# Batch 0's scans ahead of batch 3's step sizes in a Mamba, mixture-of-experts and attention kernel

**Trace summary.** The page is one execution under the profiler, slowest core; times in us unless marked ns, Lnnn a source line. Parts: engine busy times, 40 slices in busy tenths (PEclk is TensorE's granted clock), DMA queues, the critical chain, the costliest instruction groups (busy, mean ns, idle before and its releaser), DMA issues.

```text
span 568.6 us, 8045 instructions
## 1 busy us (share of the span) xinstructions
PE 516.3 (91%) x2712; PEld 233.2 (41%) x2712; DVE 463.8 (82%) x661; ACT 338.7 (60%) x495; POOL 310.2 (55%) x336
## 2 busy tenths in 40 slices
PE   2998757999999999999999998998979999999985
PEld 1533112333333333333333333565555665656643
DVE  6397396899999999999999998787878868778721
ACT  2438778865575675676477630452147776767772
POOL 2000026699799997989979997459641211112110
PEclk9999658999999999999999999999999999999997
DMA  8321690453642535444341313739533314233000
GB/s 260 129 77 51 204 356 25 150 175 120 231 149 97 180 104 192 148 147 151 134 162 56 111 55 74 152 121 183 200 114 86 87 48 104 69 83 79 14 22 18
DMA packets 46974, 69.93 MB, mean 123 GB/s; under 512 B 5579, under 2 KB 23987, under 8 KB 46355
## 3 DMA queue, kind: packets, MB, share of 16 engines
q1 hardware_dynamic: 46774, 69.33, 39.3%
q0 software_dynamic: 160, 0.10, 0.1%
HBM read 57.09 MB, written 11.93 MB: 121 GB/s over the span
## 4 chain that ended last, share of the span: by engine, by line
PE 55%; DVE 19%; issue 14%; ACT 11%; DMA 1%; SPq 0%; DVEq 0%; ACTq 0%
PE bank L594 7%; PE bank L605 6%; PE bank L1200 6%; PE bank L618 6%; PE bank L1183 6%; DVE bank L812 5%; PE bank L1140 5%; PE bank L582 3%; DVE rowmax L1498 3%; PE bank L633 3%; PE bank L1115 2%; ACT dA L724 1%; ACT probs L1365 1%; DVE hid L1480 1%; DVE h L822 1%
## 5 line engine op out<-in xcount | busy, mean ns | idle before, releaser
L842 POOL TENSOR_TENSOR hC<-h,c_rep 128x1024 f32<-128x1024 f32 x64 | 151.1, 2361 | 98.4 <-DVE h L822 96.1
L822 DVE TENSOR_TENSOR_SCAN h<-dA,bank 128x1024 f32<-128x1024 f32 x64 | 146.3, 2286 | 5.1 <-issue 3.0
L1498 DVE TENSOR_REDUCE rowmax<-bank 128x1 f32<-128x384 f32 (+3 forms) x176 | 104.5, 635 | 27.5 <-PE bank L1140 27.1
L724 ACT ACTIVATE dA<-delta_rep,A 128x512 f32<-128x512 f32 (+1 forms) x128 | 81.9, 710 | 25.8 <-DVE h L822 25.6
L848 POOL TENSOR_TENSOR ffn_rows<-ffn_rows,w_rep 128x512 f32<-128x512 f32 x64 | 81.2, 1269 | 6.3 <-PE bank L618 6.3
L594 PE MATMUL bank<-xnP,gate_g 128*128 128x512 f32 x128 | 71.1, 639 | 10.8 <-ACT silu_g L734 10.7
L1365 ACT ACTIVATE probs<-bank 128x896 f32<-128x896 f32 x64 | 59.0, 921 | 36.4 <-PE bank L1183 35.3
L812 DVE TENSOR_TENSOR bank<-du_rep,bank 128x1024 f32<-128x1024 f32 x64 | 78.3, 1223 | 0.4 <-PE bank L582 0.4
L734 ACT ACTIVATE silu_g<-bank 128x512 f32<-128x512 f32 x68 | 38.8, 596 | 65.5 <-PE bank L594 65.3
L605 PE MATMUL bank<-xnP,gate_v 128*128 128x512 f32 x128 | 69.6, 627 | 5.9 <-DVE last_du L330 3.6
L618 PE MATMUL bank<-ffn_rows,down 128*128 128x512 f32 x128 | 68.5, 617 | 0.0
(11 more groups left out here) (172 smaller groups left out, 739.1 us busy)
## 6 DMA issues: line engine op xcount, KB each, us to landing
w_rep<-comb_dram SPq DMA_DIRECT2D x64, 256.0 KB, 3.1
delta_rep<-delta_dram SPq DMA_DIRECT2D x32, 256.0 KB, 3.9
du_rep<-du_dram SPq DMA_DIRECT2D x32, 256.0 KB, 3.6
c_rep<-c_dram SPq DMA_DIRECT2D x16, 256.0 KB, 3.4
q_rows<-q_stack SPq DMA_DIRECT2D x32, 96.0 KB
k_rows<-k_stack SPq DMA_DIRECT2D x32, 96.0 KB
q_free<-q_stack SPq DMA_DIRECT2D x32, 96.0 KB
q_stack<-qk_parts SPq DMA_DIRECT2D x4, 384.0 KB, 3.4
```

The lines of the kernel that those rows point to most:

```text
L724: ins = nc.scalar.activation(dA[:, n % A_SLOTS, g, g:], delta_rep[:, r % REP_SLOTS, g, g:], ACT.Exp, scale=scale)
L822: nc.vector.tensor_tensor_scan(row(h[:, n % 2]), row(dA[:, n % A_SLOTS]), row(bank[:, DBU:DBU + 2, :]), 0.0, ALU.mult, ALU.add).then_inc(s ...
L842: nc.gpsimd.tensor_tensor(hC[:, n % C_SLOTS], h[:, n % 2], c_rep[:, q, :].unsqueeze(1).to_broadcast([P, 2, SEQ]), ALU.mult).then_inc(hC_do ...
L1498: nc.vector.reduce_max(rowmax[:, t % 2, i, heads[0]:heads[-1] + 1], src, AX_X).then_inc(max_done, 1)
```

**Starting point.**

| | before |
|---|---|
| median of 3 runs | 570.54 us (566.68 to 571.3) |
| the profiled execution | 570.57 us, span 568.6 us |
| TensorE (PE) busy | 516.3 us, 91% of the span |
| VectorE (DVE) busy | 463.8 us, 82% |
| ScalarE (ACT) busy | 338.7 us, 60% |
| GpSimd (POOL) busy | 310.2 us, 55% |

**Computes.**

```python
xn = _layernorm(x)
# Mamba, 256 inner channels, 16 states
xi, res = split(xn @ W_in); u = silu(conv1d(xi) + conv_b)
delta_r, Bm, Cm = split(u @ W_x)
delta = softplus(delta_r @ W_dt + b_dt)          # the step sizes
deltaA = exp(delta[..., None] * A)               # the decays
dBu = delta[..., None] * Bm[:, :, None, :] * u[..., None]
h = deltaA_t * h + dBu_t                         # a scan over 512 positions
y_t = einsum('bdn,bn->bd', h, C_t)
y = (y + u * D) * silu(res)
# experts, 4 of 32 for each token, weight w_e
out = sum over e of w_e * ((silu(xn @ gate_e) * (xn @ value_e)) @ down_e) + shared expert
x = x + y @ W_out + out
```

**Modification.** Batch 3's step sizes are taken out of the end of `prepare` and put into `mix`: on TensorE its projection z comes after gate 0, on ScalarE its absolute value and exponential come after the decays of periods 0 and 1 and its logarithm in period 11, on VectorE its clamp comes after scan 0. Its sum and product (delta and du) go from VectorE to GpSimd, ahead of period 14 and of period 22, and its stores from the end of `prepare` to period 24 of the DMA queue's stream. Decays 2 to 7 run in a row, with silu 0 and 1 ahead of them and silu 2 to 7 behind. TensorE's order of periods 0 to 3 is written out, and VectorE makes the expert products 0 to 2 one period later. The loads of two weights of layer 1, which lie where batch 3's delta and du lay, go from period 16 to period 32. In the DMA queue the stores of C of batch 2 and of the experts' weights come ahead of the wait for batch 0's delta and du.

```diff
 DMA queue, prepare
         store_scan(0)
+        store_c(2)
+        sp.wait_ge(comb_ready, 1)
+        sp.dma_start(T["comb_dram"], combT[:]).then_inc(comb_out, 16)
         sp.wait_ge(delta_out[0], 16)
         sp.wait_ge(du_out[0], 16)
         for r in range(2):
             load_rows(sp, T, r, "delta")
             load_rows(sp, T, r, "du")
-        store_c(2)
-        sp.wait_ge(comb_ready, 1)
-        sp.dma_start(T["comb_dram"], combT[:]).then_inc(comb_out, 16)
...
-        for b in range(1, BATCH):
+        for b in range(1, BATCH - 1):
             store_scan(b)
+        T["store_last"] = lambda: store_scan(BATCH - 1)
 ScalarE, prepare
         absolute(2)
-        low_rank(3)
         exponential(2)
         logarithm(1)
+        low_rank(3)
         logarithm(2)
-        absolute(3)
-        exponential(3)
-        logarithm(3)
+        T["last_absolute"] = lambda: absolute(BATCH - 1)
+        T["last_exponential"] = lambda: exponential(BATCH - 1)
+        T["last_logarithm"] = lambda: logarithm(BATCH - 1)
 VectorE, prepare
         finish(1)
-        positive(3)
         finish(2)
-        finish(3)
+        T["last_positive"] = lambda: positive(BATCH - 1)
 TensorE, prepare
         b_and_c(BATCH - 1, False)
-        z(BATCH - 1)
+        T["last_z"] = lambda: z(BATCH - 1)
 DMA queue, mix
-            if n == N:
+            if n == N + 8:
+                T["store_last"]()
+            if n == 2 * N:
                 sp.wait_ge(T["delta_out"][BATCH - 1], 16)
                 sp.wait_ge(T["du_out"][BATCH - 1], 16)
                 sp.dma_start(T["w_int"][:], D["w_ffn"]).then_inc(T["wint_in"], 16)
                 sp.dma_start(T["w_o"][:], D["wo"]).then_inc(T["wo_in"], 16)
-            if n == 2 * N:
                 sp.wait_ge(y_done, HALVES)
 TensorE, mix
         spread_b(0)
         gate(0)
+        T["last_z"]()
+        gate(1)
         value(0)
-        gate(1)
+        spread_b(2)
         gate(2)
+        gate(3)
         value(1)
-        spread_b(2)
-        gate(3)
+        down(0)
+        value(2)
         gate(4)
-        for n in range(1, NN):
+        spread_b(4)
+        value(3)
+        gate(5)
+        gate(6)
+        sums(0)
+        down(1)
+        gate(7)
+        value(4)
+        for n in range(4, NN):
...
-            if n % 2 == 1 and n > 1:
+            if n % 2 == 1:
                 spread_b(n + 1)
 ScalarE, mix
         for n in range(2):
             decay(n)
-        for x in range(4):
+        T["last_absolute"]()
+        T["last_exponential"]()
+        for x in range(2):
             silu(x)
-        for n in range(2, 5):
+        for n in range(2, 8):
             decay(n)
-        for x in range(4, 6):
-            silu(x)
-        for n in range(5, 8):
-            decay(n)
-        for x in range(6, 8):
+        for x in range(2, 8):
             silu(x)
...
+            if n == N - 5:
+                T["last_logarithm"]()
 VectorE, mix
+        dve.wait_ge(T["u_ready"], BATCH)
...
             if n > 0:
                 dve.wait_ge(scan_done, n)
+            else:
+                dve.wait_ge(T["low_kept"], BATCH)
             (dBu of period n)
-            if i == 0 and n > 0:
+            if i == 0 and n > 0 or n == 3:
                 expert_hidden(x - 1)
             (scan n)
-            expert_hidden(x + 1 if n == NN - 1 else x)
+            if n == 0:
+                T["last_positive"]()
+            elif n < 3:
+                expert_hidden(x - 1)
+            else:
+                expert_hidden(x + 1 if n == NN - 1 else x)
 GpSimd, mix
+        def last_delta():
+            pool.wait_ge(T["zpos_done"], BATCH)
+            pool.wait_ge(T["softlog_ready"], BATCH)
+            nc.gpsimd.tensor_tensor(T["last_delta"][:], T["last_du"][:], T["last_delta"][:], ALU.add
+                                    ).then_inc(T["delta_ready"], 1)
+
+        def last_du():
+            pool.wait_ge(T["delta_ready"], BATCH)
+            pool.wait_ge(T["u_ready"], BATCH)
+            nc.gpsimd.tensor_tensor(T["last_du"][:], T["last_delta"][:], u[:, BATCH - 1], ALU.mult
+                                    ).then_inc(T["du_ready"], 1)
+
         for n in range(NN):
             b, i, q, x = n // N, n % N, n % 8 // 2, unit(n)
+            if n == N - 2:
+                last_delta()
+            if n == N + 6:
+                last_du()
```

More of the change, by code:

```diff
@@ L130, in prepare @@
                                                                      "u0_ready"))
-    abs_done, expz_done, softlog_ready, delta_ready = (
-        sem(n) for n in ("abs_done", "expz_done", "softlog_ready", "delta_ready"))
-    du_ready = sem("du_ready")
+    abs_done, expz_done = sem("abs_done"), sem("expz_done")
+    softlog_ready, delta_ready, du_ready = (T[n] for n in ("softlog_ready", "delta_ready", "du_ready"))
     c_out, comb_out, delta_out, du_out = T["c_out"], T["comb_out"], T["delta_out"], T["du_out"]
@@ L1646, in program @@
                      "dBu_done", "scan_done", "hidden_done", "hC_done", "y_done", "y_kept", "out_kept",
-                     "lora_ready", "mamba_ready", "mixed_ready", "mixed_turned", "x1_ready"):
+                     "lora_ready", "mamba_ready", "mixed_ready", "mixed_turned", "x1_ready",
+                     "softlog_ready", "delta_ready", "du_ready"):
             T[name] = ctx.enter_context(nc.semaphore(name))
```

**Forecast.** The prediction took VectorE to bound the kernel where the change acts: 570.5 us minus 8 for the earlier start plus 0.7 for GpSimd gives about 563 us, range 559 to 567.5; faster by over 1% 0.65, within 1% 0.27.

**Effect.** Faster: a run takes 1.7% less time than it did.

| | before | after |
|---|---|---|
| median | 570.92 us (566.68 to 571.44, 4 runs) | 560.65 us (559.4 to 563.03, 4 runs) |
| ratio to before | | 0.9834, 95% interval 0.9806 to 0.9862 |
| span of the profiled execution | 568.6 us | 558.6 us |

The account below looks back on a forecast made before the run.

Parts of the forecast that it names:

- VectorE sets the pace, so a lead reaches the end: Mixing stage from scan 5 on: VectorE sets the pace, 4.04 us per scan, so the gain reaches the end.
- The start of scan 0: VectorE, free at about 71 us, starts scan 0 at about 72.5 us, 7 us earlier; 1.4 us go back to batch 3's clamp.
- The holes of the first periods: Silu 2, ending near 87 us, holds scan 3; scan 5 at 97 to 100 us, 6.5 to 9 us earlier; TensorE makes the difference.
- two saved pairs of table loads: ScalarE, first periods: decays 2 to 7 in one run save two pairs of table loads.
- GpSimd's two operations: Mixing stage: two added operations of 2.36 us each on GpSimd, with two buffers of h between, cost 0.5 to 1 us.
- the six periods assumed: GpSimd works 2.36 + 1.27 us of every 4.04, so each added operation is made up over some six periods.
- The way to slower: GpSimd's 4.7 us lag holds scans, the late logarithm (2.3 us) holds decay 16, startup gains only 6 us: 571.5 us; slower 0.08.
- the 8 us taken: Gain at scan 5 entered in the sum as 8 us, from the forecast of 6.5 to 9 us earlier.

**Why the prediction was right, and where its terms were off.**

The prediction was 563 us, 559 to 567.5, faster by over 1%; the kernel took 560.65 us, 1.66% less than before (ratio 0.9834, 0.9806 to 0.9862).

**The main cause.** The scans of batch 0 start earlier because batch 3's step sizes no longer stand ahead of them on ScalarE and VectorE, and the new order of the first periods keeps that lead. Scan 0 starts 8.6 us earlier (79.54 to 70.92 us), scan 5 9.0 us earlier (106.37 to 97.35 us), and the last of the 64 scans 9.1 us earlier. Neither part does it alone. With the step sizes moved and the old order the kernel took 569.03 us, ratio 0.9986 (0.9958 to 1.0014): scan 0 was 8.1 us early and scan 5 only 2.3 us. With the new order and the step sizes where they were it took 566.01 us, ratio 0.9938 (0.9904 to 0.9972), and scan 0 was no earlier. The other order of stores in the DMA queue goes with the moved step sizes in these runs; it wasn't tried by itself.

**VectorE sets the pace, so a lead reaches the end.** This step held. In both kernels scan 6 follows scan 5 by 4.04 us, and from scan 5 to scan 63 the lead changes from 9.02 to 9.10 us.

**The start of scan 0.** Forecast at about 72.5 us; measured at 70.92 us, and at 73.36, 72.62 and 71.45 us in three kernels that have the same operations ahead of it. Most of the spread comes from batch 2's projection on TensorE, four matmuls; first in the changed kernel, then in the one with scan 0 at 73.36 us, which has batch 3's sum and product on VectorE instead of GpSimd:

```profile
57.91 1.95 PE L434 MATMUL bank<-low,h 8*128 8x512 f32 x4 [1.42 <-DVE hC L330]
...
58.58 3.72 PE L434 MATMUL bank<-low,h 8*128 8x512 f32 x4 [2.83 <-DVE hC L330]
```

It took 1.95 us behind 1.42 us of idle time, at the full clock, in two of these executions, and 3.72 or 3.75 us behind 2.83 us of idle time in the other two; in the kernel before it took 3.75 us. Nearly 2 us of the profiled lead of 8.6 us are therefore this execution's luck. In the execution with scan 0 at 73.36 us, whose instructions up to period 13 are those of the changed kernel, scan 5 starts at 99.39 us: the lead that goes on to the end is 7.0 us there and 9.0 us in the changed kernel's profile. Both lie in the 6.5 to 9 us that were forecast.

**The holes of the first periods.** Forecast: scan 3 held by silu 2 (the gate of expert 2, on ScalarE) until about 87 us, and scan 5 at 97 to 100 us, with TensorE perhaps at the lower clock. Measured: scan 3 starts at 86.78 us and scan 5 at 97.35 us. The times came out, and silu 2 and 3 end at 86.16 us, but the wait that ended last was for TensorE: expert product 2, ahead of scan 3, waits 0.26 us for its value matmul, and expert product 4, ahead of scan 5, 2.20 us for its own. TensorE works from 74.56 us to there without a gap, at a granted clock of 0.50 to 0.52 until 85 us and 1.00 from there. So of the two causes that were forecast it was TensorE's that held the scans, and the good time for scan 3 is in part luck. The new order doesn't remove the holes (26.4 us from scan 0 to scan 5, 26.8 before); it keeps the move from adding to them.

The sum took the new order for little more than two saved pairs of table loads. It is worth far more here: with only ScalarE's order put back the kernel took 570.36 us, and scan 5 started at 108.34 us, 11 us later, of which 1.7 us lie ahead of scan 0. In that kernel decay 2 stands behind silu 3, which needs gates 2 and 3; scan 2 waits 5.8 us for decay 2, and TensorE waits 4.1 us for the expert product that stands behind scan 2 on VectorE. Its granted clock is then 0.50 from 92 to 99 us, and 1.00 in the changed kernel, so the hole is paid twice. TensorE's new order was in that kernel too and didn't keep it busy: without ScalarE's run of decays it gained nothing (569.03 us with the whole old order). Whether ScalarE's order alone would do wasn't tried.

With the step sizes moved and the whole old order, 3.6 of the 5.8 us that were lost between scans 0 and 5 went at scan 1: the first expert product stood ahead of it and waited for a value matmul that waited for batch 3's clamp. The other 2.5 us went between scans 3 and 5 (0.3 us came back between). There TensorE waited 4.26 us for silu 4, as in the kernel before; but five pairs of matmuls behind the wait took 9.04 us, before 6.53 us, and some 4.8 us at the full clock. The Trainium skill's page "TensorE: Matmul & The Clock Gate" (Part 1: The HAM clock gate) says that the number of slow matmuls at the start of the same kernel varies from run to run; these two executions show such a difference behind an idle stretch of the same length, and no run shows its cause.

**GpSimd's two operations.** Forecast: 0.5 to 1 us. Measured: nothing. VectorE never waits for GpSimd after scan 5, and around periods 14 and 22 the scans keep the spacing of the kernel before to 0.02 us. Right behind the sum GpSimd waits for a scan again two periods later (0.84 us before hC, its product of scan and C, at 145.83 us), so the lag is gone sooner than the six periods assumed; period 16 has an extra expert product on VectorE, which gives GpSimd time.

**The way to slower.** It was a GpSimd lag of 4.7 us that holds the scans, and a logarithm that holds decay 16. Neither came: the scans from 11 to 31 keep a lead of 9.0 to 9.1 us. The difference of 2.35 us between 563 and 560.65 us is roughly 1 us more at scan 5 than the 8 us taken, which the luck at scan 0 covers, 0.7 us for GpSimd that wasn't paid, and 0.9 us in the unchanged last stage, which varies by as much between executions.

**What to carry to other kernels.**

Work that only a later batch needs can be taken off the head of the engine that sets the pace, but check each hand-over of the first periods as well: moving it without the new order kept 2.3 of 8.1 us. Where several engines feed each other, follow which operation stands ahead of the one that is waited for: with decays 2 to 4 behind silu 3 on ScalarE again, the whole gain was gone. TensorE's slower clock behind a hole can cost as much as the wait: behind 4.26 us of waiting, matmuls took 9.0 us instead of some 4.8. Before placing an operation on an engine, look at what runs beside it: two operations of 1.22 us each cost 9.6 us on VectorE in the middle of the scans and nothing on GpSimd.

**What the hardware showed that was not expected.**

With batch 3's sum and product on VectorE in the mixing stage each took 3.02 us, against 1.22 us for the same shape while GpSimd was idle. The sum was issued at 134.47 us beside a GpSimd multiplication that ended at 136.41 us, and itself ended at 137.49 us, 1.08 us later; GpSimd's next operation took 2.26 us instead of 1.27. These times fit the two taking turns instead of running side by side. VectorE's dBu (du times the spread B), of the same size, takes 1.22 us beside GpSimd in every period; one of its inputs comes from PSUM, while the sum and product have both in SBUF. The Trainium skill's page "SBUF — State Buffer" (Who interferes with whom) says that a VectorE instruction with two inputs in SBUF contends with a GpSimd instruction that reads SBUF, and that one with at most one does not, outside the performance modes that use both ports; the trace agrees on both. Only these two operations show it, and no run varied the inputs alone.

The other point is how long such a delay lasts: 3.02 us on VectorE made TensorE wait 2.7 to 2.9 us, the granted clock fell to 0.69 to 0.74 and 0.50 to 0.83 in the next 4 us stretches, and the scans slipped another 1.6 and 2.1 us two and three periods later, where VectorE waited 2.8 us (1.1 us in the kernel before) and 2.0 us for a matmul of TensorE. The Trainium skill's page "TensorE: Matmul & The Clock Gate" (What's actually happening) says that TensorE's clock goes to its lower level after idle time; the rows agree.
